# Subtracting row maxima in four 32-row tiles at the end of a group, in an adaLN attention block

### What is the reference?

```python
q, k = (qk[..., 0], qk[..., 1])
sim = jnp.einsum('bihd,bjhd->bhij', q, k) * scale
attn = jax.nn.softmax(sim, axis=-1)
o = jnp.einsum('bhij,bjhd->bihd', attn, v)
```

### What was edited?

The maxima leave `columns` and go to `less_maxima`, once per group, behind the second step's scores and the second row block. Its four matmuls use 32 rows each: head 0 and head 1 of the first step, then of the second. `minus` and `m_rows` hold their rows four times over, at partitions 0, 32, 64 and 96, so the first copies and the DMAs double. `cols_mm` now rises by 2 at the end of the four.

```diff
+        Q = P // 4
...
-            return 0 if n < 1 else (n + 1) // 2 * 32
+            return 0 if n < 1 else (n + 1) // 2 * 64
...
-                for head in range(2):
-                    sp.dma_start(m_rows[n % 2][head * DH:head * DH + 1, :].rearrange("o (t n) -> o t n", n=P).bitcast(F32),
+                for i in range(4):
+                    head = i % 2
+                    sp.dma_start(m_rows[n % 2][i * Q:i * Q + 1, :].rearrange("o (t n) -> o t n", n=P).bitcast(F32),
                                  mT[n % 2][head * IT:(head + 1) * IT, :].bitcast(F32)).then_inc(m_landed[n % 2], 16)
...
-            for head in range(2):
-                G.memset(minus[head * DH:head * DH + 1, :].bitcast(F32), -1.0).then_inc(minus_made, 1)
-            wait(pool, minus_made, 2)
+            for i in range(4):
+                G.memset(minus[i * Q:i * Q + 1, :].bitcast(F32), -1.0).then_inc(minus_made, 1)
+            wait(pool, minus_made, 4)
...
-            A.copy(m_rows[0][0:1, :], first_max[0:1, :]).then_inc(first_m_made[0], 1)
+            for i in range(2):
+                A.copy(m_rows[0][2 * i * Q:2 * i * Q + 1, :], first_max[0:1, :]).then_inc(first_m_made[0], 1)
...
-            V.tensor_copy(m_rows[0][DH:DH + 1, :], first_max[DH:DH + 1, :]).then_inc(first_m_made[1], 1)
+            for i in range(2):
+                V.tensor_copy(m_rows[0][(2 * i + 1) * Q:(2 * i + 1) * Q + 1, :], first_max[DH:DH + 1, :]).then_inc(first_m_made[1], 1)
...
+
+            def less_maxima(j):
+
+                n = j // JT
                 if j == 0:
                     for made in first_m_made:
-                        wait(pe, made, 1)
-                    wait(pe, minus_made, 2)
-                elif t == 0:
+                        wait(pe, made, 2)
+                    wait(pe, minus_made, 4)
+                elif j % JT == 0:
                     wait(pe, m_landed[n % 2], m_at(n))
-                for head in range(2):
-                    at = head_rows(head)
-                    mm = T.matmul(banks[:, head, :], minus[at, :], m_rows[n % 2][at, :], start=False, stop=True)
-                mm.then_inc(cols_mm, 1)
+                for i in range(4):
+                    at = slice(i * Q, (i + 1) * Q)
+                    mm = T.matmul(scores(j + i // 2)[:, i % 2, :], minus[at, :], m_rows[n % 2][at, :], start=False, stop=True)
+                mm.then_inc(cols_mm, 2)
...
                 columns(j + 1)
                 if g == 0:
+                    less_maxima(0)
                     rows(LEAD)
                 elif j + 1 + LEAD < STEPS:
                     rows(j + 1 + LEAD)
+                if g > 0:
+                    less_maxima(j)
```

### What did one profiled run look like?

How to read it: one execution, slowest core, us unless ns; L and a number is a source line. 1 busy time by engine, 2 the same in 40 slices (tenths; PEclk the granted TensorE clock), 3 DMA queues, 4 the chain that set the end, 5 groups by cost and what they waited for, 6 DMA issues and landing times.

```text
span 232.7 us, 3286 instructions; the slowest of 8 cores (228.0 to 232.7 us)
## 1 busy us (share of the span) xinstructions
PE 213.1 (92%) x1172; PEld 112.6 (48%) x1172; DVE 169.6 (73%) x357; ACT 101.1 (43%) x135; POOL 162.1 (70%) x91
## 2 busy tenths in 40 slices
PE   7379999899999999999999899999999989999482
PEld 3177455545555454555445345544544544537151
DVE  0776687584998767766777869587867895387985
ACT  0458455644545563446335433652553356420030
POOL 4129444299869979786879779989979999970220
PEclk9979799999999999999999999999999999999978
DMA  5910000000000000000000000000000000000002
GB/s 99 241 25 0 0 4 0 0 3 2 0 0 4 0 1 3 1 0 0 3 1 0 0 3 1 1 0 4 0 0 3 2 0 0 3 0 1 0 0 90
DMA packets 5295, 2.88 MB, mean 12 GB/s; under 512 B 2920, under 2 KB 4768, under 8 KB 5280
## 3 DMA queue, kind: packets, MB, share of 16 engines
q1 hardware_dynamic: 3616, 2.55, 4.3%
q10 hardware_dynamic: 1664, 0.14, 0.6%
HBM read 2.13 MB, written 0.52 MB: 11 GB/s over the span
## 4 chain that ended last, share of the span: by engine, by line
PE 70%; DVE 16%; POOL 6%; DMA 3%; issue 2%; ACT 1%; SPq 0%; DVEq 0%; POOLq 0%; ACTq 0%
PE psum L1106 22%; PE psum L1087 14%; PE psum L1059 8%; POOL prob_sum L436 6%; DVE mx L751 5%; PE psum L1096 5%; DMA x_sb<-in_x 3%; PE psum L1120 3%; PE psum L1014 2%; PE psum L1114 2%; PE psum L1166 2%; PE psum L1031 1%; PE psum L1015 1%; PE psum L1008 1%; PE psum L1021 1%
## 5 line engine op out<-in xcount | busy, mean ns | idle before, releaser
L436 POOL TENSOR_TENSOR prob_sum<-prob_sum,probs 128x1024 f32<-128x1024 f32 x46 | 109.5, 2381 | 23.9 <-ACT probs L529 20.0
L751 DVE TENSOR_REDUCE mx<-psum 128x2 f32<-128x1024 f32 x64 | 78.0, 1222 | 31.1 <-PE psum L1059 30.4
L529 ACT ACTIVATE probs<-psum 128x1024 f32<-128x1024 f32 x64 | 62.5, 1023 | 68.7 <-PE psum L1096 68.2
L1106 PE MATMUL psum<-probs,v 128*64 128x512 f32 x256 | 62.2, 605 | 0.0
L1059 PE MATMUL psum<-k_hi,q_hi 64*128 64x512 f32 x128 | 29.5, 458 | 0.9 <-DVE mx L751 0.9
L1106 PEld LDWEIGHTS psum<-probs,v 128*64 128x64 f32 x256 | 15.4, 136 | 30.8 <-issue 24.7
L1087 PE MATMUL psum<-q_hi,k_hi 64*128 64x512 f32 x128 | 25.9, 400 | 0.4 <-DVE mx L751 0.4
L768 DVE RECIPROCAL rden<-den_sb 128x128 f32<-128x128 f32 x28 | 25.8, 934 | 0.3 <-ACT den_sb L508 0.3
L1087 PE MATMUL psum<-q_lo,k_hi 64*128 64x512 f32 x128 | 25.3, 390 | 0.0
L1087 PE MATMUL psum<-q_hi,k_lo 64*128 64x512 f32 x128 | 25.2, 389 | 0.0
L1096 PE MATMUL psum<-m_rows,minus 64*128 64x512 f32 x128 | 25.2, 388 | 0.0
(11 more groups left out here) (202 smaller groups left out, 246.3 us busy)
## 6 DMA issues: line engine op xcount, KB each, us to landing
x_sb<-in_x SPq DMA_DIRECT2D x2, 256.0 KB, 6.1
wmod_sb<-in_wmod SPq DMA_DIRECT2D x1, 384.0 KB, 7.6
w_stage<-in_w_v SPq DMA_DIRECT2D x1, 256.0 KB, 8.1
wo_sb<-in_w_out SPq DMA_DIRECT2D x1, 256.0 KB, 7.8
out<-x2b SPq DMA_DIRECT2D x2, 128.0 KB, 1.9
out<-w_stage SPq DMA_DIRECT2D x2, 128.0 KB, 1.8
m_rows<-mT SPq DMA_DIRECT2D x14, 2.0 KB
w_stage<-in_w_qk SPq DMA_DIRECT2D x1, 192.0 KB, 5.6
```

The costliest lines, as they stand in the source:

```text
L436: G.tensor_tensor(total, so_far, probs[(n * JT + t) % RING][:], ALU.add).then_inc(summed, 1)
L529: A.activation(probs[j % RING][:], scores(j).rearrange("p k n -> p (k n)"), ACT.Exp, scale=SCALE).then_inc(exp_done, 1)
L751: V.tensor_reduce(mx2[:, i % 2, :, i // 2], rows_banks(r), AX, ALU.max).then_inc(rows_max, 1)
L1106: mm = T.matmul(ps_o[head * DH:(head + 1) * DH, :], v[:, t, h * DH:(h + 1) * DH], probs[j % RING][:, head * BANK:(head + 1) * BANK], start ...
```

### How fast was the old version?

| | before |
|---|---|
| time, median of 3 runs | 237.6 us (234.76 to 240.4) |
| the profiled execution: its own time | 234.53 us |
| the profiled execution: span of its slowest core | 232.7 us (cores 228.0 to 232.7) |
| granted TensorE clock, by core | 0.970 to 0.989 |
| busy: PE, PEld | 213.1 us (92%), 112.6 us (48%) |
| busy: DVE, ACT, POOL | 169.6 us (73%), 101.1 us (43%), 162.1 us (70%) |
| chain that ended last | PE 70%, DVE 16%, POOL 6%, DMA 3%, issue 2%, ACT 1% |

### What was expected?

TensorE, going from matmul to matmul, was taken to set the attention loop's pace, with VectorE's row maximum and GpSimd's last sums close behind; -2.0 + 1.1 + 0.4 + 1.5 - 0.7 = +0.3 us, predicting 237.8 us (234.0 to 242.0).

### What happened to the run time?

Change in run time: +6.8%.

| | before | after |
|---|---|---|
| time, median | 236.18 us (234.52 to 240.4, 4 runs) | 251.54 us (250.52 to 252.18, 4 runs) |
| the profiled execution: its own time | 234.53 us | 252.18 us |
| the profiled execution: span of its slowest core | 232.7 us | 250.4 us |
| granted TensorE clock, by core | 0.970 to 0.989 | 0.949 to 0.974 |
| busy: PE, PEld | 213.1, 112.6 us | 223.7, 108.0 us |

The ratio of after to before is 1.068 (95% interval 1.057 to 1.080): slower, by some 16 us. The medians are over all runs, while the ratio leaves out the slow ones, in which the cores of one die took longer at a lower granted clock. The forecast was no change (237.8 us, at most 242.0).

The account below looks back on a forecast made before the run.

Parts of the forecast that it names:

- the way to the other side: Attention loop: four tiles do not stream together, cost two pairs again, delays stay; about 243 us; slower by over 2%: 0.18.
- The second row block waits for VectorE and starts 1.82 us into the group, in place of 2.17: Attention group: the second row block needs the bank VectorE reads, so TensorE, there after 1.7 us, waits until about 1.82.
- an ordinary group saves 0.12 us, 17 times: Groups up to unit 6: 17 of 23 save 0.12 us each on TensorE, 2.0 us in all.
- the last groups, without row blocks, save 0.2 each: End of the attention loop: the last three groups save 0.7 us together.
- The exponentials come 1.1 us later, which costs 1.1 us once, at GpSimd's last sums: Unit 6: first exponentials wait for the quad, delaying ScalarE's result and GpSimd's back-to-back sums; 1.1 us lost.
- perhaps 0.4 elsewhere: Other units: tight denominators may lose 0.4 us through the later exponentials.
- save nothing: Some six of the 23 groups up to unit 6 already end on VectorE's chain (row maximum, low parts): no saving.
- Copying the first maxima twice costs 1.5 us: First maxima: doubled copy puts 0.69 us on the chain; first exponentials and value copies come later; 1.5 us in all.

### Why was the prediction wrong?

The measured loss is 6.8% (251.5 us against 236.2 by the medians of all runs), and its main cause is the new place of the maxima, behind the second row block of a group: with that order alone and the old 64-row tiles the kernel was already 6.0% slower (248.5 us against 234.4). In that place the exponentials come later, and TensorE has to stop and start again in every group that has row blocks. The four tiles do not pay for it, because a block of them costs TensorE as much as the two pairs that it replaces: a group without row blocks took 2.05 us to its weighing before and 2.03 after.

The forecast was a sum near zero, of +0.3 us (on its 237.6 that makes 237.9 and not 237.8). Its steps, and the way to the other side that it named:

- *The second row block waits for VectorE and starts 1.82 us into the group, in place of 2.17.* Right: 1.83 us.
- *So an ordinary group saves 0.12 us, 17 times; the last groups, without row blocks, save 0.2 each.* This step failed. An ordinary group became 0.28 us longer (4.37 to 4.65), and one without row blocks stayed as it was (3.92 to 3.90). The forecast priced the four tiles at 0.22 us, the step from one 64-row pair to the next. They do start together, but stand 0.32 us behind the pair ahead and keep the next matmul off for 0.43 us. With two 32-row tiles per step in the old place the distance was the same 0.43 us and the kernel took 258.7 us, so the price hangs on having a block of another size at all and not on the number of its tiles. And a row block that had to wait took 0.34 us to the next pair, not 0.23: the pause was counted, the new start was not. With both steps' maxima subtracted by 64-row pairs ahead of the row block, ordinary groups were back at 4.39 us.
- *The exponentials come 1.1 us later, which costs 1.1 us once, at GpSimd's last sums, and perhaps 0.4 elsewhere.* The lateness was there (2.89 us into an ordinary group against 1.55) and so was that loss (1.19 us in its group). But it was not the only one. In the third groups of units 2, 3 and 5 (after the change of unit 4 too) TensorE waits on a VectorE chain that the forecast took as fixed ("save nothing"); it holds a join of two halves of the maxima, which ended with a GpSimd operation before and after. With the exponentials later, GpSimd's operation ended later too, the join grew from 0.55 to 1.65 us, and each of these groups lost 1.1 us or more. Delaying the exponentials alone, with TensorE's work untouched, made the kernel 2.9% slower; of the 5.9 us by which its groups grew, 3.6 lie in the third groups of units 2, 3 and 5 and in the one behind GpSimd's last sums. With the join in the changed kernel written as a reduction over one input it took 0.17 us everywhere and those groups fell from 7.09 to 5.71 us. The Trainium skill, "SBUF — State Buffer", Who interferes with whom, has the rule: a VectorE instruction with two SBUF inputs contends with a GpSimd one that reads SBUF, and a reduction never does on this chip; the trace agrees, at 1.65 and 0.17 us.
- *Copying the first maxima twice costs 1.5 us.* About the right size: the first `weigh` came at 45.1 to 45.9 us in the three profiles with doubled copies and at 42.7 to 43.7 in those with single ones. Part of the spread is the clock: among the cores that had spent the same 6.8 us at half clock by then, the medians are 45.6 and 43.8 us. The second copy holds 0.69 us of the chain; the rest was not taken apart.
- *On the other side, the tiles do not stream together and all waits stay: 243 us.* The direction was right and its condition wrong: they stream together and still save nothing, and its 243 us holds neither the new start of TensorE in each group nor the joins.

By the median of the eight cores `weigh` of the last group came 17.9 us later; 2.3 us of that were there at the first `weigh`. The loop from the one to the other took, on cores whose granted clock stayed full, 161.0 us before, 167.0 with the late exponentials alone (brought about once by a later wait of ScalarE, once by 64-row pairs for both steps ahead of the second row block), 174.8 with 64-row pairs behind that row block, and 174.3 with the whole change. So the late exponentials carry 6.0 us and the place behind the row block another 7.8; the four 32-row tiles in place of two pairs add nothing to the loop.

What remains is the clock, of which the forecast had no term. Before, no core's granted clock fell in the loop; in the changed kernel it stood at half for 3.4 to 10.2 us on seven of eight cores, whose loops took 174.7 to 178.1 us, against 174.3 us on the eighth. The falls came in kernels where TensorE stood idle for 6 to 11 us of the loop (beside the changed one, on two or three cores of each of four: ScalarE's later wait, the 64-row pairs behind and ahead of the row block, and the changed kernel with the reduction), and in none where it stood idle for 2 or 3 (the kernel before, and the one with 32-row tiles in the old place). That the idle time brings the falls is therefore likely, but no run tried it by itself, and why the changed kernel has more of them than the one with 64-row pairs in the same order stays open.

### What carries over to other kernels?

A smaller tile is priced with the change of size on both sides of it: a lone block of small tiles between larger ones must save some 0.4 us here (0.2 us where the size would have changed behind it anyway) before it saves anything. Before an operation is moved later in a steady loop, look at who waits for its result and with what that one shares a path; a chain on another engine is a fixed length only as long as nothing it contends with moves. A short two-input VectorE operation on a waited-for chain beside a busy GpSimd was better written with one input here.

### What did the runs show of the hardware?

- Two or four matmuls of 32 rows behind matmuls of 64 rows held TensorE for 0.43 us to the next size (64 or 128 rows) and started 0.10 us later than a pair of the same size would (0.33 us, not 0.23); a pair of 64 rows right behind them took 0.33 us to the next, and a pair among its like takes 0.23 us.
- VectorE's two-input join of 8 elements took 0.17 us where GpSimd stood aside and up to 2.3 us (in the kernel before with ScalarE's later wait) where GpSimd's 2.4 us additions were running; the reduction with one input took 0.17 us in all eight places, also in the midst of such an addition (94.05 us, within the one from 93.32 to 95.70).
- TensorE's granted clock fell to half within the loop, for 3.4 to 10.2 us in sum on a core, in five kernels where TensorE stood idle for 6 to 11 us of that loop, and in none of the two where it stood idle for 2 or 3 us.
